# K and Q stacks copied together, the score scale moved into Wq, and four LayerNorms applied by ScalarE

**Trace summary.** How to read it: one execution, slowest core, us unless ns; L and a number is a source line. 1 busy time by engine, 2 the same in 40 slices (tenths; PEclk the granted TensorE clock), 3 DMA queues, 4 the chain that set the end, 5 groups by cost and what they waited for, 6 DMA issues and landing times. The chain is left out here.

```text
span 256.0 us, 4360 instructions; the slowest of 8 cores (249.9 to 256.0 us)
## 1 busy us (share of the span) xinstructions
PE 207.9 (81%) x1472; PEld 193.3 (76%) x1472; DVE 180.6 (71%) x524; ACT 151.6 (59%) x446; POOL 103.9 (41%) x111
## 2 busy tenths in 40 slices
PE   0038686957789699899999999999999999886760
PEld 0037585956789598899998999999999999774550
DVE  2463679699677555689679875555464487999895
ACT  2036638444457448179999689999679745632210
POOL 3064592635510000121813266448345636556431
PEclk9999798695799858999999999999999999999796
DMA  6999804434334332300000000000000000000004
GB/s 150 273 334 309 297 35 103 103 92 103 96 92 104 87 89 51 76 0 0 4 0 4 0 4 0 0 3 0 3 0 0 4 1 0 3 0 0 0 1 164
DMA packets 9254, 16.54 MB, mean 65 GB/s; under 512 B 2064, under 2 KB 4368, under 8 KB 8720
## 3 DMA queue, kind: packets, MB, share of 16 engines
q1 hardware_dynamic: 9232, 16.26, 22.3%
HBM read 8.92 MB, written 1.05 MB: 39 GB/s over the span
## 5 line engine op out<-in xcount | busy, mean ns | idle before, releaser
L556 ACT ACTIVATE sm<-ps,s1neg 128x128 f32<-128x128 f32 x64 | 22.9, 388 | 16.6 <-DVE s1neg L865 14.6
L404 POOL TENSOR_TENSOR n_ve<-n_mv,eps_t 128x2 f32<-128x2 f32 x20 | 4.2, 208 | 66.9 <-DVE n_mv L800 66.9
L442 POOL TENSOR_TENSOR hT_lo<-he,hT_hi 128x512 fp32r<-128x512 f32 x16 | 20.6, 1293 | 16.9 <-ACT hT_hi L618 16.9
L267 PE MATMUL ps<-w_lo,xT_hi 128*128 128x258 f32 x16 | 6.3, 392 | 18.6 <-DVEq L736 17.2
L267 PE MATMUL ps<-hT_lo,w_hi 128*128 128x256 f32 x64 | 18.5, 289 | 0.1
L267 PEld LDWEIGHTS ps<-w_lo,xT_hi 128*128 128x128 f32 x16 | 4.3, 267 | 18.8 <-issue 17.2
L267 PE MATMUL ps<-w_lo,hT_hi 128*128 128x258 f32 x64 | 18.4, 287 | 0.0
L945 DVE SCALAR_TENSOR_TENSOR he<-he,ps 128x512 f32<-128x512 f32 x16 | 10.9, 685 | 10.5 <-ACT he L489 10.4
L267 PE MATMUL ps<-val_lo,pT_hi 128*128 128x128 f32 x64 | 18.3, 285 | 0.0
L269 PE MATMUL ps<-val_hi,pT_hi 128*128 128x128 f32 x64 | 18.2, 284 | 0.0
L268 PE MATMUL ps<-val_hi,pT_lo 128*128 128x128 f32 x64 | 18.1, 283 | 0.0
(11 more groups left out here) (240 smaller groups left out, 864.2 us busy)
## 6 DMA issues: line engine op xcount, KB each, us to landing
qs<-qq_hi SPq DMA_DIRECT2D x32, 64.0 KB, 2.0
ks<-kk_hi SPq DMA_DIRECT2D x32, 64.0 KB, 2.0
xt<-in_x_t SPq DMA_DIRECT2D x4, 256.0 KB, 11.2
xn<-in_x_n SPq DMA_DIRECT2D x4, 256.0 KB, 13.7
raw_Wqkvo<-in_weights SPq DMA_DIRECT2D x1, 1024.0 KB, 9.0
att_h<-in_att_rows SPq DMA_DIRECT2D x2, 512.0 KB, 11.9
raw_Wh<-in_weights SPq DMA_DIRECT2D x1, 1024.0 KB, 16.1
raw_Wout<-in_weights SPq DMA_DIRECT2D x1, 1024.0 KB, 19.7
```

Of the source, the lines that this page charges most:

```text
L267: nc.tensor.matmul(dst, a[0], b[1], start=start, stop=False)
L404: nc.gpsimd.tensor_tensor(ve, var, eps_t[:], ALU.add).then_inc(S[n + "_rs"], 1)
L442: nc.gpsimd.tensor_tensor(g.hT[1][:, h], g.he[:, h % 2].rearrange("p (c n) -> p c n", c=C), f(g.hT[0][:, h]), ALU.subtract).then_inc(S["h_ ...
L556: last = nc.scalar.activation(g.sm[:, r], g.bank(u % 2, slice(r * P, (r + 1) * P)), ACT.Exp, bias=g.s1neg[:, u % 2, r:r + 1], scale=SCALE, ...
```

**Old kernel.**

- device time, median of 3 runs: 256.44 us (254.79 to 256.81)
- the profiled execution: 257.89 us, span of its slowest core 256.0 us
- PE, DVE, ACT, POOL busy: 81%, 71%, 59%, 41% of the span
- PE's waits for a K stack's copies, 28 to 115 us: 5.8 us in 4 waits, longest 2.4 us
- stack copy, issue to landing: 2.0 us

**Computes.**

```python
# x: (64, 128, 256); adj: (128, 128)
x = layernorm(x + gat(x, adj))                     # n0
x = layernorm(x + attention(x, adj))               # n1, 8 heads of 32
x = layernorm(x + gat_heads_ffn(x, adj))           # n2 inside, then n3
x = layernorm(x + message_passing(x, adj))         # n4

def attention(h, adj):
    q, k, v = heads(h @ Wq.T + bq), heads(h @ Wk.T + bk), heads(h @ Wv.T + bv)
    s = einsum(q, k) / sqrt(32);  s = where(adj == 0, -inf, s)
    return merge(softmax(s) @ v) @ Wo.T + bo
def layernorm(x): return (x - mean(x)) / sqrt(var(x) + 1e-5)
```

**Patch.** q and k now share one tile of four parts (k_hi, k_lo, q_hi, q_lo), and the two stacks share another, so that one copy fills a part of both: 12 copies of 128 KB for a pair. They wait for q and k together. Wq and bq are multiplied by 1/sqrt(32) once on ScalarE, so the scores need no scale, and the negated maximum comes straight from the reduction; a term that depends on the mask's empty rows is added once to the bias row instead of to every maximum. In n0, n1, n3 and n4 GpSimd makes also -mean * rstd, and ScalarE applies scale and offset in place of VectorE. The order of stages on every engine is another one.

```diff
-STACK = 16 * 2 * 3 * R
+STACK = 16 * 3 * R
 "SP":
-        stq.0 stk.0 stq.1 stk.1 stq.2 stk.2 stq.3 stk.3 out.0 out.1 out.2 out.3
+        st.0 st.1 st.2 st.3 out.0 out.1 out.2 out.3
...
+            def stack(g):
+                for name in ("q_hi", "q_lo", "k_hi", "k_lo"):
+                    sp.wait_ge(S[name], g.all)
...
+                sp.wait_ge(S["v_ps"], g.all)
+                sp.wait_ge(S["xr"], g.all)
+                for j, which in enumerate((slice(0, 3, 2), slice(1, 3), slice(0, 4, 3))):
+                    for r in range(R):
+                        sp.dma_start(f(g.stacks[DH * j:DH * (j + 1), r:r + QS + 1:QS]), f(g.kq[DH * r:DH * (r + 1), which])) \
+                          .then_inc(S[f"stack{g.i}"], 16)
...
             def rsqrt(g, k):
...
+                nc.gpsimd.tensor_tensor(g.off[:, k], g.mv[:, k, :, 0], minus_t[:], ALU.mult).then_inc(S[n + "_rs"], 1)
+                pool.wait_ge(S[n + "_rs"], g(1, 4))
                 nc.gpsimd.tensor_tensor(rs, ve, pow_t[:], ALU.pow).then_inc(S[n + "_rs"], 1)
+                pool.wait_ge(S[n + "_rs"], g(3, 4))
+                nc.gpsimd.tensor_tensor(g.off[:, k], g.off[:, k], rs, ALU.mult).then_inc(S[n + "_rs"], 1)
...
+                    if name == "Wq":
+                        act.wait_ge(S["cols_in"], 16)
+                        nc.scalar.activation(colsb[:, BQ], colsb[:, BQ], ACT.Identity, scale=SCALE).then_inc(S["Wq_scaled"], 1)
+                        nc.scalar.activation(src, src, ACT.Identity, scale=SCALE).then_inc(S["Wq_scaled"], 1)
+                        act.wait_ge(S["Wq_scaled"], 2)
...
+            def normed(k, name, rows_of):
+                    for b in range(G):
+                        last = nc.scalar.activation(rows_[:, b], rows_[:, b], ACT.Identity, scale=g.rs[:, k, b:b + 1], bias=g.off[:, k, b:b + 1])
...
-                        last = V.tensor_scalar(rows_[:, b], rows_[:, b], g.mv[:, k, b, 0:1], g.rs[:, k, b:b + 1], ALU.subtract, ALU.mult)
...
-                    V.tensor_reduce(g.s1max[:, w], g.bank(w).rearrange("p (r n) -> p r n", r=R), AX, ALU.max) \
+                    V.tensor_reduce(g.s1neg[:, w], g.bank(w).rearrange("p (r n) -> p r n", r=R), AX, ALU.max, negate=True) \
                      .then_inc(S["smax"], 1)
-                    dve.wait_ge(S["smax"], g.nth(f"s{u}"))
-                    V.tensor_scalar(g.s1neg[:, w], g.s1max[:, w], -SCALE, valid[:, 2:3], ALU.mult, ALU.add).then_inc(S["sneg"], 1)
```

**Estimate beforehand.** The prediction took SyncE's queue of 96 stack copies, issued one behind the other, to set the pace where the change acts. Its terms summed as 256.4 - 7 - 2 + 1 = 248.4 us, range 241.5 to 255.0 us.

**Outcome.** Run time went down by 6.4%.

The kernel after the change takes 241.59 us (median of 4 runs, 239.13 to 243.28), the kernel before beside it 256.16 us: a ratio of 0.936 (interval 0.929 to 0.943). The profiled execution took 239.13 us, the least of the four. A ratio leaves out executions that were slowed, on one die or as a whole (here 243.20 and 243.28 us), so it can differ a little from the quotient of two medians, which is 0.943 here.

What follows compares the result with a forecast made beforehand.

Steps and rivals of the forecast that it cites:

- One queue sets the pace: Front: SyncE issues 96 K and Q stack copies one behind another, from 37.67 to about 106.84 us, while TensorE lacks work.
- a fixed issue cost: SyncE's copies: issue cost is mostly fixed, 0.65 us for 128 KB, so a pair needs 7.8 us instead of 14.4.
- About half of the 13 us lost between 60 and 100 us back, 7 us, and 2 us before that: TensorE's front: of 13 us lost to idle time and low clock, 7 us return, plus 2 us before 60 us.
- VectorE gets some room early: Front: moving the LayerNorms to ScalarE takes 32 x 0.406 us off VectorE; no separate gain was put in the sum.
- 1 us lost: Tail, a chain of latencies: the last pair pays about 0.5 us in each of two LayerNorms, 1 us in all.
- What the front gains is carried to the end: TensorE from 120 to 200 us is busy 79.94 of 80 us at full clock, so earlier gains persist.

**Why the prediction was right in its direction and too small in its size.**

**The main cause.** The time fell from 256.2 to 241.6 us because TensorE no longer runs dry between 40 and 100 us. The last copy into a stack is issued at 85.5 instead of 106.3 us, and TensorE's waits for stacks fell from 5.8 to 1.4 us. On the slowest core its idle time from 40 to 100 us fell from 10.8 to 3.7 us, and the low clock that went with its waits (0.74, 0.84 and 0.74 in the three stretches of 20 us) became 1.00, worth an estimated 11.2 us more (busy time times one minus the clock). In the profiled executions (spans of 256.0 and 236.5 us, the latter of the fastest of four) 16.5 of the 19.5 us are gained by the start of the last head product (197.4 to 180.9 us); from there to the end it is 3.0 us.

**No single part does it.** The common copies alone, put into the kernel before, gave 254.03 us (-1.2%). The whole change without them took 260.81 us (+1.4%), without its order of stages 258.44 us (+1.2%), with n0 alone back on VectorE 257.52 us, at the least 255.83 (no gain), with the other three LayerNorms back 253.66 us (-1.2%), and without the score scale in Wq 246.02 us (-4.3%). Undoing any one loses part or all of the gain, so the losses add up to several times 6.4%, and no share can be given to a part.

**"One queue sets the pace", with a fixed issue cost: right on the cost, half right on the pace.** The prediction took 0.65 us for a copy of 128 KB; it is 0.597 us. With separate copies TensorE waits 12.6 us for stacks in the new order. But the queue relieved alone, in the kernel before, gave 1.2%. What the prediction didn't ask is what paces the front once the queue is free: with the common copies alone, SyncE waits 21.1 us between its copies for the low parts of Q and K, and the last of K is made at 87.4 us. With the whole change it is made at 77.1 us, and those waits are 8.4 us.

**"About half of the 13 us lost between 60 and 100 us back, 7 us, and 2 us before that": this step failed.** On the slowest core the terms are 12.2 us (13.4 to 1.2) and 6.0 us (8.6 to 2.6), 18 instead of 9. The prediction halved the loss because the last pair's copies would be no faster. But the last pair's K was made at 77.1 instead of 93.9 us, its last copy was issued 20.8 us sooner, and nearly the whole loss went. The two halves of that loss, idle time and low clock, hang together too: behind a wait the clock can fall, so a wait removed can give back more than its length. With the score scale undone, one core waited 2.55 us for a stack where its neighbour waited 0.50; it then ran 12 us at a granted clock of 0.50 and fell 7.7 us further behind, all of it carried to the end. That the time, 241.59 us, still lies inside the stated range, by 0.09 us, is luck: the sum gave 248.4.

**The order of stages and the score scale had no price.** Without the new order the last pair's K was made at 88.0 us, SyncE waited for it, and the whole gain was gone (258.44 us). With the 16 small operations for the scale back on VectorE, about a third of the gain was gone (246.02 us); most of that is one to three late cores in an execution, as the median core lost some 1.5 of its 15 us.

**"VectorE gets some room early": far too small a word.** With n0 alone back on VectorE the whole gain was gone. VectorE's own work for n0 is 8 operations of 0.41 us, 3.3 us; but with it, five or six VectorE operations on each core met GpSimd's work and stalled, 10.5 to 11.7 us in all from 28 to 80 us. A product of 0.42 us took 4.41 us and ended with one of GpSimd's weight splits, and two subtract-and-multiplies took 3.19 instead of 0.73 us. The kernel before, with n0 on VectorE in its own order, has no such stall on any core: the collision comes with the new order, and ScalarE's n0 avoids it. With n1, n3 and n4 back on VectorE instead, two of n1's operations took 2.63 us beside GpSimd's, TensorE then waited 1.75 us, and its clock from 100 to 120 us fell from 1.00 to 0.74 (cores 4, 5 and 7; 0.83 on core 6). The Trainium skill ("SBUF — State Buffer", section "Who interferes with whom") says that a VectorE instruction with two SBUF inputs contends with a GpSimd instruction that reads SBUF, as tensor_scalar can in its two-port modes, and that the second to issue blocks until the first is done. The trace agrees: the product ended at 47.45 us and the split ahead of it at 47.16, the two subtract-and-multiplies at 60.67 and the next split at 60.20.

**The tail, "1 us lost": wrong in sign.** ScalarE does take longer for a LayerNorm, 0.60 against 0.41 us, and GpSimd's additions stand in the chain. Yet from the last head product to the end it takes 55.6 us instead of 58.6. With the four LayerNorms on VectorE in the new order it took 59.1 us where each stood close behind its statistics, 64.8 where they stood late, and with them on ScalarE in the old order 61.3. Neither alone gains, the two together do, and the prediction counted only the latency of two LayerNorms. The Trainium skill ("ScalarE: Activation LUTs", section "What ACT_TABLE_LOAD costs") gives an ACTIVATE 186 ns + 0.833 ns per element, and 93 ns for each pointer operand: an estimate of 585 ns for 256 elements and two pointers. The trace agrees, with 584 to 618 ns.

**"What the front gains is carried to the end": right.** From 120 to 200 us TensorE was busy 79.94 us before and 78.58 after, at full clock, and the 16.5 us are all there at the end.

**What stays open.** The run with all four LayerNorms back on VectorE at ScalarE's places (263.96 us) and the one with the new order put into the kernel before (274.04 us) mix the engine with the place in the list: in the first TensorE waited up to 4.7 us for a LayerNorm that stood late. Why one core's last stack came late with the score scale undone isn't shown. The new list was made for the whole change; no list was fitted anew to a kernel that lacks one part, so such a part may be worth less than its removal cost here.

**What to carry to other kernels.**

Price a wait of TensorE with the low clock that can follow it, in one case here three times the wait's length, and where all of such a stretch's waits may go, count the whole loss of that stretch as what may come back. When a pacing queue is relieved, ask which data it will wait for next, and move their production forward in the same change. Before leaving or putting an elementwise operation on VectorE, look at what GpSimd runs at that time: in this kernel 3.3 us of such work cost about 14 us (255.83 against 241.59 us).

**What the runs showed of the hardware that was not expected.**

- A short VectorE product of two SBUF tiles that started within a long GpSimd operation lasted until that was done: 4.41 instead of 0.42 us. VectorE operations with one input in PSUM ran inside such a split at their usual time: two in 0.87 us, from 44.71 us on, inside the split from 43.70 to 48.28 us of the changed kernel.
- Twice the bytes cost hardly more to issue: 0.597 us for 128 KB, 0.576 us for 64 KB; landing took 2.4 instead of 2.0 us.
- A wait of 2.55 us was enough to put one core at a granted clock of 0.50 for the next 12 us, while its neighbour, with 0.50 us, stayed at 1.00. Waits differ in this: in the kernel before, one of 2.39 us was followed by 0.50 and one of 1.75 us by 1.00, and with n1, n3 and n4 back on VectorE the clock fell behind one of 1.75 us too.
